# New constants for a computed order of work, and normalisation of the last stages on DVE

## What was changed

The pieces and their arithmetic stay. For stages from SELF2 on, POOL still computes the power, and DVE (`lnx`) subtracts the mean and multiplies. The durations of `steps()`, the hop (now one for each engine), the number of maxima ahead, the lags, the skew between streams, the ranks and a new rank by kind of piece are other values, and a candidate up to `SLACK` later than the first may now win by rank. All lists, the banks of the pieces and the sizes of the filler follow from these.

```diff
@@ -134,10 +134,15 @@
 
 
 
+def normed_by(u, which):
+
+    return [("ln", u, which)] + ([] if norm_on_pool(u[0]) else [("lnx", u, which)])
+
+
 def prep(s, b):
 
     u = (s, b)
-    norm = [("ln", u, 0), ("hT", u, 0)]
+    norm = normed_by(u, 0) + [("hT", u, 0)]
     if s == SELF0:
         return norm
     if s == SELF2:
...
@@ -244,8 +249,8 @@
 
 PV_LAG = 2
 TK_LAG = 2
-TK_LAGS = {4: 4, 2: 2, 6: 3, 5: 3}
-MX_AHEAD = 2
+TK_LAGS = {4: 4, 2: 2, 6: 3, 5: 3, 1: 2}
+MX_AHEAD = 3
 BOTH = (SELF0, 0)
 
 FIRST = [("ln", BOTH, 0), ("lnx", BOTH, 0), ("mod", 0), ("hT", BOTH, 0), ("k", BOTH), ("q", BOTH),
@@ -259,7 +264,7 @@
 
 AFTER = {"cT": ("cnx",), "ck": ("cT",), "cv": ("cT",), "cnx": ("cn",)}
 
-NEEDS = {"ln": ("proj", "down"), "hT": ("ln",), "k": ("hT",), "ks": ("hT",), "q": ("hT",),
+NEEDS = {"ln": ("proj", "down"), "lnx": ("ln",), "hT": ("ln", "lnx"), "k": ("hT",), "ks": ("hT",), "q": ("hT",),
          "qs": ("hT",), "v": ("hT",), "stack": ("k", "ks", "q", "qs"), "kstack": ("stack",), "qstack": ("stack",),
          "m": ("mx",), "mT": ("m",), "save": ("pv",), "oT": ("save",), "onT": ("oT",), "proj": ("onT",), "ha": ("hT",), "hb": ("ha",),
          "down": ("ha", "hb")}
@@ -270,29 +275,40 @@
 
     name, s = x[0], x[1][0] if x[0] not in ALONE else None
     n = TQ[s] if s is not None else 1
-    if name in ("ln", "hT", "k", "ks", "v") and s == SELF2:
+    if name in ("ln", "lnx", "hT", "k", "ks", "v") and s == SELF2:
         n = TH
-    more = 0.5 + 0.5 * n
     if name == "tk":
-        search = {SELF2: 0.6, WINDOW: 0.35, TOPK16: 2.3}.get(s, 0.4)
-        return [("T", 0.5), ("V", search), ("S", 0.6 if s == SELF2 else 0.8)]
+        turn, search, exps = {WINDOW: (0.62, 0.33, 0.79), TOPK16: (0.51, 2.3 if x[2] == 0 else 3.05, 0.83),
+                              SELF2: (0.43, 0.6, 0.59), CROSS2: (0.64, 0.51, 0.83)}.get(s, (0.51, 0.51, 0.83))
+        return [("T", turn), ("V", search), ("S", exps)]
     if name == "ex":
-        return [("T", 0.22), ("S", 0.5)] if s == SELF0 else [("T", 0.45), (item_reader(x), 0.55)]
+        return [("T", 0.22), ("S", 0.49)] if s == SELF0 else [("T", 0.22 if s == WINDOW else 0.44),
+                                                              (item_reader(x), 0.48 if item_reader(x) == "S" else 0.61)]
     if name in ("q", "k") and s == WINDOW:
-        return [("T", 0.9), (reader(x), 0.7 / more)]
-    return {"ln": [("V", 0.3 + 0.3 * n), ("P", 0.5 + 0.45 * n)], "hT": [("T", 0.12 * n), ("S", 0.35 * more)],
-            "q": [("T", 0.22 * n), (reader(x), 0.2 * more)], "k": [("T", 0.22 * n), ("V", 0.2 * more)],
-            "ks": [("T", 0.22 * n), ("V", 0.4 * more)], "qs": [("T", 0.22), ("V", 0.4)],
-            "v": [("T", (0.4 if s == WINDOW else 0.22) * n), ("V", 0.3 * more)], "stack": [("V", 1.0 if s and x[1][1] else 2.0)],
-            "kstack": [("T", 0.75), (reader(x), 0.6)], "qstack": [("T", 0.75), (reader(x), 1.2)],
-            "mod": [("T", 1.4), ("V", 0.5)], "cn": [("V", 0.9), ("P", 1.1)], "cnx": [("V", 0.6)], "cT": [("T", 0.4), ("V", 0.6)],
-            "ck": [("T", 0.9), ("S", 1.2)], "cv": [("T", 0.9), ("V", 1.2)],
-            "mx": [("T", 0.22), ("V", 0.6)], "m": [("V", 0.6)], "mT": [("T", 0.1 * n), ("S", 0.2 * more), ("D", 2.2)],
-            "pv": [("T", 1.1 if s == SELF2 else 0.3 if (s or 0) > SELF2 else 0.55)], "save": [("S", 0.5)], "tkend": [("V", 0.6)],
-            "keep": [("P", 1.0)], "oT": [("T", 0.43), ("V", 0.5)], "onT": [("T", 0.11 * n), ("S", 0.2 * more)],
-            "proj": [("T", 0.22 * n), ("V", 0.2 * more)], "ha": [("T", 0.9), ("S", 1.2)], "kb": [("P", 2.2)],
-            "hb": [("T", 0.9), ("V", 0.8 / more)], "down": [("T", 0.9 * n), ("V", 0.2 * more)], "out": [],
-            "gate": [("T", 1.0), ("V", 0.6)]}[name]
+        return [("T", 0.86), (reader(x), 1.0)]
+    if name == "ln":
+        return [("V", 0.62 * n), ("P", 1.36 if norm_on_pool(s) else 0.55)]
+    if name == "v":
+        return [("T", 0.22 * n), ("V", 0.34 if s == WINDOW else 0.2 if s == SELF2 else 0.6)]
+    if name == "pv":
+        return [("T", {SELF2: 1.04, CROSS2: 0.41, CROSS3: 0.41}.get(s, 0.62))]
+    return {"lnx": [("V", 0.3)], "hT": [("T", 0.11 * n), ("S", 0.34)],
+            "q": [("T", 0.22), (reader(x), 0.25)], "k": [("T", 0.22), ("V", 0.21)],
+            "ks": [("T", 0.22), ("V", 0.54)], "qs": [("T", 0.22), ("V", 0.54)],
+            "stack": [("V", 1.06 if s and x[1][1] else 2.1)],
+            "kstack": [("T", 0.65), (reader(x), 0.5)], "qstack": [("T", 0.65), (reader(x), 1.2)],
+            "mod": [("T", 1.4), ("V", 0.47)], "cn": [("V", 0.67), ("P", 1.1)], "cnx": [("V", 0.5)],
+            "cT": [("T", 0.3), ("V", 0.5)], "ck": [("T", 0.9), ("S", 0.74)], "cv": [("T", 0.9), ("V", 0.8)],
+            "mx": [("T", 0.22), ("V", 0.6)], "m": [("V", 0.7)], "mT": [("T", 0.24), ("S", 0.15), ("D", 2.2)],
+            "save": [("S", 0.48)], "tkend": [("V", 0.83)], "keep": [("P", 1.85)], "oT": [("T", 0.43), ("V", 0.5)],
+            "onT": [("T", 0.11), ("S", 0.16)], "proj": [("T", 0.22), ("V", 0.2)], "ha": [("T", 0.86), ("S", 1.0)],
+            "kb": [("P", 2.25)], "hb": [("T", 0.86), ("V", 1.04)], "down": [("T", 0.86), ("V", 0.2)], "out": [],
+            "gate": [("T", 0.86), ("V", 0.6)]}[name]
+
+
+def norm_on_pool(s):
+
+    return s < SELF2
 
 
 def table_of(x):
@@ -405,14 +421,14 @@
             return ASIDE_RANK
         if x[0] in ALONE:
             return 0
-        return HASTE * progress[x] + RANK[x[1][0]][x[1][1]]
+        return HASTE * progress[x] + RANK[x[1][0]][x[1][1]] + KIND_RANK.get(x[0], 0.0)
 
     while any(queues.values()):
         starts = {(b, e): max(ready(b, e, *queue[0]),
                               free[e] + TABLE_LOAD * (e == "S" and table_of(queue[0][0]) not in (None, table)))
                   for (b, e), queue in queues.items() if queue}
         first = min(starts, key=starts.get)
-        b, e = min((be for be in starts if be[1] == first[1] and starts[be] <= starts[first]),
+        b, e = min((be for be in starts if be[1] == first[1] and starts[be] <= starts[first] + SLACK),
                    key=lambda be: rank(queues[be][0][0]))
         start = starts[b, e]
         x, k = queues[b, e].pop(0)
@@ -429,7 +445,7 @@
                 outs[:] = outs[1:] + [NEVER]
                 turns.append(x[1])
         free[e] = end = start + steps(x)[k][1]
-        end += HOP
+        end += HOP[e]
         order[e].append(x)
         ended[x, e] = end
 
@@ -458,7 +474,7 @@
 NEVER = float("inf")
 
 LATE = {('gate', 0): 26.0}
-HOP = 0.3
+HOP = {'T': 0.22, 'V': 0.139, 'S': 0.29, 'P': 0.039}
 TABLE_LOAD = 1.3
 FILLER = 0.0135
 
@@ -466,18 +482,20 @@
 FILL_PART = 0.5
 FILL_MOST = 160
 
-LAG = 0
-SKEW = 1
-HASTE = 3.527
-STACK_RANK, STACK_HASTE = 0.728, 0.278
-ASIDE_RANK = 0.86
-RANK = [[0.398, 0.396, 0.741, 1.516],
-        [1.045, 0.891, 0.349, 0.033],
-        [-0.281, 0.494, 1.553, 0.18],
-        [1.202, 1.854, -0.028, 0.03],
-        [0.545, 1.308, 0.576, 1.264],
-        [0.029, 1.157, 0.25, 0.709],
-        [0.816, 0.521, 0.181, 0.64]]
+LAG = 1
+SKEW = 2
+SLACK = 0.007
+KIND_RANK = {'k': 0.111, 'pv': 0.295, 'tk': -0.086, 'kstack': -0.37, 'stack': 0.098, 'q': 0.255, 'ln': -0.45, 'v': 0.531, 'proj': -0.162, 'm': -0.012, 'down': -1.422, 'oT': 0.115, 'hb': -0.036, 'ex': 0.017, 'mT': 0.176}
+HASTE = 2.963
+STACK_RANK, STACK_HASTE = 0.014, 1.035
+ASIDE_RANK = 0.464
+RANK = [[0.194, 1.324, 0.495, 1.516],
+        [0.011, 0.681, -0.357, 0.353],
+        [-0.837, 0.681, -0.038, -0.067],
+        [1.608, -0.551, -0.12, -0.271],
+        [1.257, 1.191, 1.298, -0.25],
+        [-0.096, 1.739, 0.004, 0.709],
+        [0.691, 1.103, -0.065, 0.64]]
 NO_BANK = ("ln", "lnx", "cn", "cnx", "stack", "m", "tkend", "keep", "kb", "out", "ex", "pv", "save")
 
 
@@ -686,7 +704,8 @@
                                   [x for x in ACT_ORDER if x[0] not in NO_BANK and reader(x) == "S"])
         variance = Count(sem("variance_ready"), norms(DVE_ORDER))
         rstd_ready = Count(sem("rstd_ready"), norms(POOL_ORDER))
-        normed = Count(sem("normed"), [x for x in named(POOL_ORDER, "ln") if x != ("ln", BOTH, 0)])
+        normed_by_pool = Count(sem("normed_by_pool"), [x for x in named(POOL_ORDER, "ln") if x[1][0] and norm_on_pool(x[1][0])])
+        normed_by_vector = Count(sem("normed_by_vector"), [("ln",) + x[1:] for x in named(DVE_ORDER, "lnx") if x[1:] != (BOTH, 0)])
         context_normed = Count(sem("context_normed"), [("cnx",)])
         first_part = Count(sem("first_part_made"), [("k", BOTH), ("q", BOTH)])
         roped = Count(sem("roped"), named(DVE_ORDER, "qs", "ks"))
@@ -708,6 +727,11 @@
         summed = Count(sem("values_summed"), named(PE_ORDER, "pv"))
         saved = Count(sem("outputs_saved"), named(ACT_ORDER, "save"))
 
+        def wait_normed(engine, x):
+
+            normed = normed_by_pool if norm_on_pool(x[1][0]) else normed_by_vector
+            engine.wait_ge(normed.sem, normed[x])
+
         def bank(x):
             return banks[BANK_OF[x][0]]
```

(24 more changed lines are left out.)

## The computation

```python
# layer 0: self-attention over 512 tokens, cross-attention, gelu MLP
x = x + gate_a * (attn(modulate(ln(x))) @ W_proj + b_proj)
x = x + cross(ln(x), ln(ctx)) @ W_cproj + b_cproj
x = x + gate_m * (gelu(modulate(ln(x)) @ W_mlp1 + b_mlp1) @ W_mlp2 + b_mlp2)
# layer 1: attention in shifted windows of 64, cross-attention over the 16 best scores, gated MLP
h = h_mod(ln(x)); x = x + g_msa * (window_attn(h) @ w_so + b_so)
scores = q @ k.T / sqrt(8); top_s, top_i = top_k(scores, 16)
x = x + g_mca * (softmax(top_s) @ v[top_i] @ w_co + b_co)
x = x + g_mlp * ((silu(a) * b) @ w_m2 + b_m2)
# layer 2: masked self-attention with rotary embedding, masked cross-attention, gelu MLP
x = x + g_msa * (attn(rope(q), rope(k), v, mask) @ attn_out_W)
x = x + g_x * cross(ln(x), ctx); x = x + g_mlp * mlp(ln(x))
# layer 3: cross-attention to the context, both sides normalised and modulated
x = x + (cross(ada_ln(x), ada_ln(ctx)) @ Wp + bp)
# ln: (x - mean) / sqrt(var + eps) over the 128 channels
```

## Baseline

| | before |
|---|---|
| time, median of 3 runs | 342.67 us |
| the profiled execution's own time | 342.1 us |
| its span (slowest core, core 2) | 340.3 us |
| busy PE / DVE / ACT / POOL | 301.0 / 213.8 / 202.7 / 101.0 us |
| filler matmuls (L1418) | 59.4 us in 238 |
| mean granted TensorE clock, cores 0 to 7 | 0.950 to 0.970 |
| chain that ended last, by engine | PE 58%, DVE 22%, ACT 9%, POOL 6%, issue 4% |

### Profiler output for the unedited kernel

How to read it: one execution, slowest core, us unless ns; L and a number is a source line. 1 busy time by engine, 2 the same in 40 slices (tenths; PEclk the granted TensorE clock), 3 DMA queues, 4 the chain that set the end, 5 groups by cost and what they waited for, 6 DMA issues and landing times.

```text
span 340.3 us, 8405 instructions; the slowest of 8 cores (336.3 to 340.3 us)
## 1 busy us (share of the span) xinstructions
PE 301.0 (88%) x3058; PEld 201.3 (59%) x3058; DVE 213.8 (63%) x848; ACT 202.7 (60%) x562; POOL 101.0 (30%) x147
## 2 busy tenths in 40 slices
PE   8599996999999988999988987949896899888886
PEld 3145554565676776788857664526695767634443
DVE  5749799738574415344586989997378877523132
ACT  5442483686878955697797764546652258426342
POOL 5000108902204007120415454477765100010220
PEclk9969798999999979899999999896999999999999
DMA  6897000000000000000000000000000000000000
GB/s 158 249 317 266 1 3 1 3 3 3 3 3 3 2 2 2 0 3 2 4 1 3 3 2 1 0 4 0 2 2 2 2 0 3 2 0 3 0 0 10
DMA packets 2891, 9.06 MB, mean 27 GB/s; under 512 B 597, under 2 KB 1826, under 8 KB 2466
## 3 DMA queue, kind: packets, MB, share of 16 engines
q1 hardware_dynamic: 2760, 8.48, 8.1%
q10 hardware_dynamic: 90, 0.04, 0.0%
HBM read 8.40 MB, written 0.07 MB: 25 GB/s over the span
## 4 chain that ended last, share of the span: by engine, by line
PE 58%; DVE 22%; ACT 9%; POOL 6%; issue 4%; DVEq 0%; POOLq 0%; ACTq 0%
PE bank L1402 12%; PE bank L1554 5%; PE bank L1418 5%; PE outputs L1698 5%; PE bank L1646 4%; PE bank L1454 4%; PE bank L1515 4%; PE bank L1594 3%; DVE left L1342 3%; POOL xhat L874 3%; ACT L956 3%; PE outputs L1713 3%; DVE left L1151 2%; DVE mmax L1317 2%; DVE top L1336 2%
## 5 line engine op out<-in xcount | busy, mean ns | idle before, releaser
L1418 PE MATMUL bank<-spread_out 128*128 128x512 bf16 (+13 forms) x238 | 59.4, 331 | 2.7 <-ACT context_then_hidden L1084 0.8
L870 POOL TENSOR_TENSOR rstd<-veps,half_neg 128x1 f32<-128x1 f32 x27 | 15.3, 565 | 141.9 <-DVE veps L1137 141.9
L1317 DVE TENSOR_REDUCE mmax<-bank 128x1 f32<-128x512 f32 x64 | 40.8, 684 | 17.3 <-PE bank L1515 17.2
L1324 DVE TENSOR_REDUCE shift<-bank 128x4 f32<-128x308 f32 (+2 forms) x56 | 28.2, 519 | 29.6 <-PE bank L1554 20.1
L1071 ACT ACTIVATE PQ_others<-bank,shift 128x77 f32<-128x77 f32 (+1 forms) x144 | 34.5, 336 | 12.8 <-DVE shift L1345 8.3
L972 ACT ACTIVATE PT<-bank 128x512 f32<-128x512 f32 x64 | 35.7, 605 | 10.4 <-PE bank L1646 10.2
L1418 PEld LDWEIGHTS bank<-spread_out 128*128 128x128 bf16 x238 | 23.8, 104 | 21.7 <-DVE mmax L1317 3.6
L1071 ACT ACTIVATE PQ<-bank,shift 128x77 f32<-128x77 f32 (+2 forms) x96 | 29.4, 404 | 9.4 <-DVE shift L1324 4.4
L974 ACT ACTIVATE PT<-bank 77x512 f32<-77x512 f32 (+2 forms) x44 | 26.4, 608 | 6.1 <-PE bank L1402 6.1
L1554 PE MATMUL bank<-KCB,QC 128*128 128x308 f32 x80 | 28.6, 465 | 0.3
L1220 DVE COPY PT<-bank 77x512 f32<-77x512 f32 (+2 forms) x28 | 19.1, 684 | 15.1 <-PE bank L1402 11.9
(11 more groups left out here) (160 smaller groups left out, 591.5 us busy)
## 6 DMA issues: line engine op xcount, KB each, us to landing
W<-in_w SPq DMA_DIRECT2D x1, 1920.0 KB, 25.0
ada_then_heads<-in_ada SPq DMA_DIRECT2D x1, 1664.0 KB, 10.2
Wg<-in_raw SPq DMA_DIRECT2D x1, 1088.0 KB, 19.3
rows<-in_row SPq DMA_DIRECT2D x1, 896.0 KB, 16.9
context_then_hidden<-in_wc SPq DMA_DIRECT2D x1, 512.0 KB, 14.3
rope<-in_rope SPq DMA_DIRECT2D x1, 512.0 KB, 21.0
vrows<-in_vrow SPq DMA_DIRECT2D x1, 448.0 KB, 12.7
W<-in_w SPq DMA_DIRECT2D x1, 384.0 KB, 19.4
```

The lines of the kernel that those rows point to most:

```text
L1317: dve.tensor_reduce(mmax[:, b, t, h:h + 1], src[:, :], AX, ALU.max).then_inc(empty, 1)
L1324: dve.tensor_reduce(shift[:, b, n % PQ_SLOTS[b], 0:CB[s]], src[:, 0:CB[s] * KEYS[s]].rearrange("p (i k) -> p i k", i=CB[s]), AX, ALU.min)\
L1418: pe.matmul(to[:, 0:n], operands[:, 0:P], operands[:, 0:n], start=True, stop=True)
```

## On the chip

The edit saved 3.2% of the run time.

The kernel after takes 331.38 us (median of 4 runs, 330.24 to 333.27) against 342.61 for the kernel before: ratio 0.9677, 95% interval 0.9629 to 0.9724, so 11.2 us faster. The profiled execution took 330.24 us with a span of 328.4 on its slowest core. In some runs one die is over 1% longer than the other at a lower clock; medians are over all runs, while ratios and the fit further down leave these runs out.

What follows compares the result with a forecast made beforehand. The prediction took the kernel as bound by waits inside fixed per-engine orders, by different engines in different stretches. Its sum was 342.7 - 1.5 (normalisation) - 4.5 (order) = 336.7 us, range 330.0 to 344.0.

Steps and rivals of the forecast that it cites:

- The normalisation on DVE: From the second self-attention on, moving it from POOL saves 0.5 us at each of three single-stream tail places: 1.5 us.
- the four normalisations in the preparation of the second self-attention: Interleaved there; moving them to DVE adds at most as much as the tail's 1.5 us, and nothing was counted.
- The order: From 200 to 230 us, recomputed lists win back a quarter of TensorE's 17.9 us without useful work: 4.5 us.
- The mechanism named for it, the skew of two: Streams may stand further apart, so one's top-16 search can run beside another's score and sum matmuls.
- The tail's filler: In the single-stream tail, 14.78 us of filler in 41 us stays, since order can't shorten a dependent chain.
- The way to the slower side: Pieces listed ahead of readiness block all four streams, losing a quarter of the 17.9 us: 345.7 us; chance of slower 0.17.

## Afterwards

### Why the prediction was right, and where it was not

**Direction and size.** The prediction was 336.7 us with a range of 330 to 344; the kernel takes 331.38. The time lies in the range, near its lower end. The gain forecast was 6 us and the gain measured is 11.2. That the time fell inside a range this wide is in part luck: of the two terms of the sum, one was too large and the other about half of what it should have been.

**The main cause** is the new order of the pieces, and it brings nearly all of the gain. With the lists kept and only the normalisation put back on POOL the kernel takes 333.74 us, still 2.2% below the kernel before, and on cores of the same granted clock it is within 0.2 us of the kernel after (326.2 against 326.0 us at 0.979). Under the new order TensorE's idle time falls from 39.3 to 32.5 us and its filler matmuls from 59.4 to 55.9 us of the span, at the same arithmetic. In the mean of all cores the gain is 12.0 us, of which about 2.9 go with a higher mean granted clock (0.963 before, 0.976 after) and about 9 are left at equal clock.

**The normalisation on DVE**, forecast at 1.5 us from three places of the single-stream tail at 0.5 each: right for the tail, not for the sum. From the start of the power on POOL to the transpose it takes 0.98 us where it took 1.52, so the three give 1.6. With this move alone undone, the tail takes 64.5 us instead of 62.9 on seven of eight cores. The prediction counted nothing for the four normalisations in the preparation of the second self-attention. There the move costs 1.4 us (43.3 against 41.9 us from the start of the last block of the top-16 search to the first mask matmul, at the same clock): on DVE one of them takes 2.39 us in place of 0.345, beside a long POOL instruction. The move as a whole is worth about 0.2 us at equal clock. The 2.4 us that undoing it costs on the slowest core are mostly the clock.

**The order, forecast at 4.5 us, was mis-sized.** The prediction took the gain from one place: a quarter of the 17.9 us in which TensorE did no useful work between 200 and 230 us, while DVE was searching. The overlap did come about: during the search TensorE's useful time rose from 35.1 to 42.1 us. But its idle time and filler there fell by only 3.0 us. As much was won in each of the two stretches ahead of it (2.8 up to the last row maximum of the first self-attention, 2.9 from there to the search), where TensorE already looked 90% and 95% busy. Part of that busyness was filler, 14.6 and 9.0 us. The prediction's sum left these stretches out. So the term of 4.5 us stands against about 9 at equal clock.

**The mechanism named for it, the skew of two, is not what the gain hangs on.** Setting the skew back to one and nothing else loses nearly all of it (340.64 us), which looks like proof. It isn't: with ranks searched for a skew of one under the old step times the kernel took 330.0 us, and 327.31 with the rank by kind also taken out. That last kernel has the skew, the step times, the hop and the rank by kind undone, little but other rank numbers in their place, and it beats the change. (Three maxima ahead and a `SLACK` of 0.007 are still in it; a searched kernel with two maxima and no `SLACK` took 334.58 us.) With new step times, searches of the same length gave 340.95 us at a skew of one and 325.66 at two. So the skew, the step times and the rank by kind matter only as parts of a set of constants that were found together, and what decides is the order that the set happens to give. Whether truer step times help on average can't be told from one search for each setting.

**The tail's filler was said to stay.** From the first mask matmul of the second self-attention to the end the span went from 64.7 us (275.6 to 340.3) to 62.9 (265.5 to 328.4). The 1.8 us are about the three normalisations. The dependent chain is otherwise as it was, as forecast; its filler went from 18.9 to 16.4 us.

**The way to the slower side**, lists that block streams on the chip and lose what they should win, with 345.7 us, did not happen here. It is real all the same: of the orders tried, one whose plan (the simulation at build time) promised 2.4 us less than that of the change came out 9.6 us slower, at 340.95 us.

### What to carry to other kernels

When fixed lists for several engines come from a search over ranks, an ablation of one constant shows that the set fits together, not that the constant matters: search again for each setting, with the same effort, before naming an ingredient. Take several of the best plans to the chip, since orders 2 us apart in the plan were 10 apart in time, and expect a plan that was pressed low to give part of its gain back: the lowest of all (279.4 us) was the fastest on the chip, but 4 us short of its promise, and the next (286.9) was 12 short. In a kernel that fills idle time with dummy matmuls, count idle time and filler together and in every stretch; a stretch that looks 95% busy still held 12.5 us of them in 73. And compare a small change on cores with the same granted clock: a move worth 0.2 us looked like 2.4 on the slowest core.

### What the runs showed of the hardware that was not expected

The normalisation that moved to DVE can be held up by POOL. In the kernel after, one of the seven instructions took 2.38 to 2.39 us on each of the eight cores, where the median is 0.345, and it lay beside POOL's spreading of the context keys. With the normalisation on POOL the two follow each other on one engine, and the first mask matmul of the second self-attention comes 1.4 us sooner after the top-16 search. Two rows of the timeline (core 2), and the row of the line with minimum, median and maximum duration in ns:

```profile
246.82 2.39 DVE L1205 TENSOR_SCALAR xhat<-X,mv,rstd 128x128 f32<-128x128 f32 x1
246.87 2.25 POOL L945 TENSOR_TENSOR KCB<-ctx_k,cols 128x1232 f32<-128x1232 f32 x1
```

```profile
L1205 DVE TENSOR_SCALAR xhat<-X,mv,rstd x7: 330/345/2387, 234.5 to 313.3; 128x128 f32<-128x128 f32 x7
```

DVE's instruction ended at 249.21, 0.09 us after POOL's at 249.12. Another that reads and writes SBUF, `mres` on 128x8 elements, took 2.17 us at 40.66 in the same kernel while POOL spread keys from 38.33 to 42.80. The Trainium skill, "SBUF — State Buffer", section "SBUF: two separate sides", calls the port pair that DVE and GpSimd share an exclusive lock, held for a whole instruction while the other engine waits; on DVE's side it names operations in a 2-port mode or with two SBUF inputs. These rows agree with it. The plan of the kernel has no such term, so it can't keep the two engines' pieces apart.

The second thing is how much the clock spreads cores that run the same lists: 322.2 us at 0.993 and 331.5 us at 0.959 in one run of the kernel after. The stretch from the start of the last block of the top-16 search to the first mask matmul takes 39.5 us on a core at full clock and 43.3 on one at 0.88, with the same lists. Since the metric is the slowest core, an order is also judged by its unluckiest core.
